# A new order of steps on all engines of a four-layer graph kernel, with fewer products of zeros

**Trace summary.** One profiled execution on the slowest core, in us unless ns is written; L12 is line 12 of the kernel. 1 busy time (PEld: TensorE's weight loads), 2 busy tenths in 40 slices (PEclk: granted clock), 3 DMA queues, 4 the chain that ended last, 5 costly groups with the idle time before them and its releaser, 6 DMA issues. The chain is left out here.

```text
span 186.6 us, 4526 instructions; the slowest of 8 cores (183.7 to 186.6 us)
## 1 busy us (share of the span) xinstructions
PE 177.4 (95%) x1427; PEld 152.5 (82%) x1427; DVE 150.2 (81%) x562; ACT 132.5 (71%) x431; POOL 96.4 (52%) x133
## 2 busy tenths in 40 slices
...
DMA packets 4982, 9.20 MB, mean 49 GB/s; under 512 B 608, under 2 KB 3424, under 8 KB 4576
## 3 DMA queue, kind: packets, MB, share of 16 engines
...
q10 hardware_dynamic: 288, 0.07, 0.2%
...
## 5 line engine op out<-in xcount | busy, mean ns | idle before, releaser
L978 ACT ACTIVATE probs<-probs,negtop 128x128 f32<-128x128 f32 x64 | 24.9, 404 | 2.5 <-DVE negtop L661 2.5
L661 DVE CUSTOM_DVE_ANT_0 probs<-bank,hide 128x128 f32<-128x128 f32 x96 | 21.6, 283 | 2.2 <-PE bank L1290 1.7
L477 POOL TENSOR_TENSOR probs<-probs,rsum 128x512 f32<-128x512 f32 x8 | 8.3, 1042 | 28.2 <-DVE rsum L768 28.2
L470 POOL TENSOR_TENSOR probs<-probs,rsum 128x512 f32<-128x512 f32 x16 | 16.4, 1043 | 5.2 <-DVE rsum L685 5.1
L1180 PE MATMUL bank<-wout_hi,headsT_hi 128*128 128x256 f32 x64 | 18.6, 291 | 0.0
L443 POOL TENSOR_TENSOR x_all<-x_all,rows 128x512 f32<-128x512 f32 x12 | 15.7, 1321 | 5.2 <-DVE hn L558 4.4
L1180 PE MATMUL bank<-wout_hi,headsT_lo 128*128 128x256 f32 x64 | 18.0, 281 | 0.0
L1180 PE MATMUL bank<-wout_lo,headsT_hi 128*128 128x256 f32 x64 | 18.0, 281 | 0.0
L546 DVE BATCH_NORM_STATS2 st<-x_all 128x6 f32<-128x256 f32 x32 | 12.3, 414 | 6.0 <-DMA x_all<-in_x 4.8
L1381 PE MATMUL bank<-probsT,whs 128*128 128x128 f32 x128 | 16.6, 277 | 0.0
L1381 PEld LDWEIGHTS bank<-probsT,whs 128*128 128x128 f32 x128 | 15.6, 191 | 0.8 <-DVE whs L762 0.2
...
## 6 DMA issues: line engine op xcount, KB each, us to landing
...
```

Source lines behind the costliest of these rows:

```text
L470: nc.gpsimd.tensor_tensor(probs0[:, p, r], probs0[:, p, r], rsum0[:, p, r, :].unsqueeze(2).broadcast_to([N, 4, N]), ALU.mult).then_inc(don ...
L661: return nc.vector.tensor_tensor_reduce(dst, src, hide, scale=-1.0, scalar=-HIDE, op0=ALU.add, op1=ALU.min, accum_out=negated_top)
L978: last = nc.scalar.activation(probs0[:, p, r, i, :], probs0[:, p, r, i, :], ACT.Exp, bias=negtop0[:, p, r, i:i + 1], scale=-1.0, accum_out ...
```

**Starting point.**

- time, median of 3 runs: 188.32 us (188.21 to 188.43)
- profiled execution, its own time: 188.35 us
- its span (slowest of 8 cores): 186.6 us
- TensorE busy: 177.4 us, 95%
- VectorE busy: 150.2 us, 81%
- ScalarE busy: 132.5 us, 71%
- GpSimd busy: 96.4 us, 52%
- TensorE idle, 10 to 15 us: 2.09 of 5.00 us
- TensorE idle, 55 to 175 us: 0

**Task.**

```python
h = jnp.maximum(_layernorm(x), 0.0)
q = split_heads(h @ Wq.T + bq); k = split_heads(h @ Wk.T + bk); v = split_heads(h @ Wv.T + bv)   # 8 heads of 32
scores = where(adj == 0, -inf, q @ k.T / sqrt(32)); x = x + softmax(scores) @ v @ Wo.T + bo
...
x = x + deg * (h @ Wi.T + b) + adj @ (h @ Wj.T)                   # layer 1
...
x = x + layernorm(ffn(out) + out)                                 # layer 2: 4 graph-attention heads, one output head, FFN
...
x = x + concat(softmax(leaky(e)) @ h3, h3)                        # layer 3
```

**Patch.** All four tables are written anew and KEEP_WARM goes from 20 products to 13. The functions stay as they are. On TensorE the q and k projections of group 0 stand together and the first scores come right behind the turn of group 1; on VectorE the scaling of bq goes from behind `h_lo:0` to behind the first moments; the last results come in the order of groups 1, 0, 3, 2 in place of 0 to 3. Some steps also change their engine (`norm.1:2` goes from GpSimd to VectorE).

```diff
-KEEP_WARM = (12, 8)
+KEEP_WARM = (9, 4)
...
     "tensor": """
-        warm.0@7 turn_h:0@0 turn_adj:0@1 warm.1@7 project_q:0@2 turn_h:1@3 project_k:0@4 bias0:0@5 turn_h:2@6
-        scores0:0@7012<turn_h:0,turn_adj:0,project_q:0 scores0.1:0 turn_h:3@4<project_k:0 project_k:1@3<turn_h:1
...
+        warm.0@6 turn_h:0@0 turn_adj:0@1 warm.1@6 project_q:0@2 project_k:0@3 turn_h:1@4 bias0:0@5
+        scores0:0@6701<turn_h:0,turn_adj:0 turn_h:2@2<project_q:0 scores0.1:0 turn_h:3@3<project_k:0 project_q:1@4<turn_h:1
...
     "vector": """
-        stats:0 moments:0 masks:0 norm:0 wqkv_lo:0 h_lo:0 bq:0 stats:1 moments:1 stats:2 norm:1 moments:2 stats:3 moments:3
-        norm:2 norm:3 h_lo:1 top0.1:0 bo_row:0 top0.2:0 late_masks:0 top0.3:0 h_lo:3 v:1 rsum0.2:0 top0:0 wf_rows:0 h_lo:2
...
-        moments.4:3 rsum4.1:0 norm.3:3 x3:1 rsum4.1:1 x3:0 norm.4:3 x3.1:0 top4:2 x3.1:1 top4.1:2 rsum4:2 rsum4.1:2 top4:3
-        top4.1:3 x3:2 rsum4:3 x3.1:2 rsum4.1:3 x3:3 x3.1:3""",
+        stats:0 moments:0 bq:0 masks:0 norm:0 wqkv_lo:0 h_lo:0 stats:1 moments:1 stats:2 moments:2 norm:1 stats:3 norm:2
+        moments:3 norm:3 h_lo:1 top0.2:0 bo_row:0 h_lo:2 top0:0 top0.1:0 v:1 rsum0.2:0 h_lo:3 k:1 rsum0:0 top0.3:0 rsum0.1:0
+        late_masks:0 top0.3:1 wf_rows:0 probsT0.2:0 rsum0.3:0 top0:1 top0.1:1 top0.2:1 rsum0.3:1 k:2 w3_f_in:0 rsum0:1 b1:0
...
+        top4.1:2 rsum4:0 top4:3 x3:0 rsum4.1:2 rsum4:3 top4.1:3 top4:2 x3.1:2 x3:3 rsum4.1:3 rsum4:2 x3.1:3 x3:2""",
     "scalar": """
-        wqkv_hi:0 wqkv_hi.1:0 h_hi:0 wqkv_hi.2:0 adjT:0 q:0 h_hi:1 woT_hi:0 k:0 w1_hi:0 h_hi:2 h_hi:3 exp0.1:0 k:1 exp0.2:0
...
+        wqkv_hi:0 wqkv_hi.1:0 h_hi:0 wqkv_hi.2:0 adjT:0 q:0 woT_hi:0 k:0 h_hi:1 w1_hi:0 h_hi:2 h_hi:3 exp0.2:0 q:1 exp0:0
...
     "gpsimd": """
-        rstd:0 wqkv_lo.1:0 wqkv_lo.2:0 rstd:1 rstd:2 rstd:3 woT_lo:0 w1_lo:0 bias:0 bias:2 bias:3 bias:1 probs0.2:0
...
+        rstd:0 wqkv_lo.1:0 wqkv_lo.2:0 rstd:1 rstd:2 rstd:3 woT_lo:0 w1_lo:0 bias:2 bias:3 probs0.2:0 bias:0 probs0.1:0
...
```

More of the change, by code:

```diff
@@ L50 @@
     "tensor": """
-        warm.0@7 turn_h:0@0 turn_adj:0@1 warm.1@7 project_q:0@2 turn_h:1@3 project_k:0@4 bias0:0@5 turn_h:2@6
-        scores0:0@7012<turn_h:0,turn_adj:0,project_q:0 scores0.1:0 turn_h:3@4<project_k:0 project_k:1@3<turn_h:1
-        project_q:1@0<scores0.1:0 project_v:1@5<bias0:0 project_v:0@1<scores0.2:0 wh_f:0@3<project_k:1
-        project_q:3@2<scores0.3:0 scores0:1@0457<project_q:1,turn_h:3,project_v:1,scores0:0 scores0.1:1 turn0.2:0@3<wh_f:0
-        project_k:2@6<turn_h:2 turn0:0@1<project_v:0 project_q:2@7<scores0.3:1 turn0.1:0@5<scores0.2:1
@@ L56 @@
[L56 to L100, removed]
@@ L101 @@
-        attend4:3@7<turn4:2 attend4.1:3@6<turn4.1:2""",
-    "vector": """
-        stats:0 moments:0 masks:0 norm:0 wqkv_lo:0 h_lo:0 bq:0 stats:1 moments:1 stats:2 norm:1 moments:2 stats:3 moments:3
-        norm:2 norm:3 h_lo:1 top0.1:0 bo_row:0 top0.2:0 late_masks:0 top0.3:0 h_lo:3 v:1 rsum0.2:0 top0:0 wf_rows:0 h_lo:2
[L105 to L110, removed]
-        norm.2:1 moments.1:3 top2.1:0 rsum2:0 own1:2 rsum2.1:0 own1.1:2 h_lo.2:1 x1:2 stats.2:2 moments.2:2 factors2:1
-        h_lo.1:3 heads_elu:0 whs:1 heads_elu.1:0 heads_lo:0 top2:1 heads_lo.1:0 own1.1:3 h_lo.2:2 whs.1:1 rsum2:1 top2.1:1
-        own1:3 probsT2:1 x1:3 rsum2.1:1 heads_elu.3:0 factors2:2 heads_elu.2:0 whs.2:1 stats.2:3 heads_lo.2:0 moments.2:3
-        heads_lo.3:0 top2:2 norm.2:3 whs:2 top2.1:2 rsum2:2 heads_elu.1:1 h_lo.2:3 rsum2.1:2 heads_lo.1:1 factors2:3
-        heads_elu.3:1 heads_lo.3:1 wh2_f:0 top2:3 wh2_f.1:0 heads_elu:1 wh2.1:0 whs.2:3 rsum2:3 heads_lo:1 top3:0 whs.3:3
-        rsum3:0 heads_elu.2:1 top2.1:3 heads_lo.2:1 top3.1:0 heads_elu.1:2 rsum3.1:0 heads_elu:2 heads_lo.1:2 heads_lo:2
-        wh2_f:1 wh2:1 rsum2.1:3 heads_elu.3:2 heads_elu.2:2 heads_lo.3:2 whs:3 top3:1 probsT2.1:3 heads_lo.2:2 out_elu:0
-        rsum3:1 out_elu.1:0 wh2_f.1:1 heads_elu:3 heads_lo:3 heads_elu.1:3 heads_elu.2:3 heads_lo.1:3 heads_lo.2:3
-        heads_elu.3:3 wh2_f:2 wh2:2 top3.1:1 heads_lo.3:3 out_elu:1 rsum3.1:1 wh2_f.1:2 top3:2 wh2.1:2 rsum3:2 wh2_f:3
-        top3.1:2 rsum3.1:2 out_elu.1:1 top3:3 y_stats:0 y_moments:0 y_norm:0 y_stats.1:0 rsum3:3 y_moments.1:0 y_norm.1:0
-        stats.3:0 y_stats:1 moments.3:0 y_moments:1 x2.1:0 y_norm:1 stats.4:0 norm.3:0 moments.4:0 y_stats.1:1 out_elu.1:2
-        y_moments.1:1 out_elu:2 y_norm.1:1 stats.3:1 moments.3:1 norm.4:0 wh2_f.1:3 x2.1:1 stats.4:1 moments.4:1 top3.1:3
-        y_stats:2 y_moments:2 rsum3.1:3 norm.4:1 y_norm:2 y_stats.1:2 x2:2 y_moments.1:2 stats.3:2 out_elu:3 moments.3:2
-        y_norm.1:2 out_elu.1:3 x2.1:2 stats.4:2 moments.4:2 norm.3:2 top4:0 y_stats:3 y_moments:3 rsum4:0 y_norm:3 top4:1
-        y_stats.1:3 y_moments.1:3 x2:3 rsum4:1 stats.3:3 y_norm.1:3 moments.3:3 x2.1:3 top4.1:0 stats.4:3 top4.1:1
-        moments.4:3 rsum4.1:0 norm.3:3 x3:1 rsum4.1:1 x3:0 norm.4:3 x3.1:0 top4:2 x3.1:1 top4.1:2 rsum4:2 rsum4.1:2 top4:3
-        top4.1:3 x3:2 rsum4:3 x3.1:2 rsum4.1:3 x3:3 x3.1:3""",
@@ L128 @@
-    "scalar": """
-        wqkv_hi:0 wqkv_hi.1:0 h_hi:0 wqkv_hi.2:0 adjT:0 q:0 h_hi:1 woT_hi:0 k:0 w1_hi:0 h_hi:2 h_hi:3 exp0.1:0 k:1 exp0.2:0
-        q:1 exp0.3:0 exp0:0 wh_hi:0 q:3 k:2 exp0.2:1 q:2 exp0.1:1 wout_hi:0 exp0:1 probsT0.2:1 att0T:0 exp0.3:1 exp0:2
-        exp0.3:2 exp0.2:2 probsT0:1 exp0.1:2 att0T:1 probsT0.3:2 h_hi.1:0 exp0.2:3 probsT0.2:2 exp0.3:3 mj.1:0 v:3 exp0.1:3
-        mj:0 att0T:2 exp0:3 h_hi.1:1 probsT0.2:3 probsT0.3:3 wf_hi:0 probsT0.1:3 mj:1 mj.1:1 h_hi.2:0 att0T:3 whs.1:0
-        h_hi.1:2 leaky2:0 leaky2.1:0 whs:0 exp2:0 mj:2 exp2.1:0 mj.1:2 h_hi.2:1 whs.2:0 probsT2:0 whs.3:0 probsT2.1:0
-        h_hi.1:3 heads_exp:0 heads_exp.1:0 heads_hi:0 whs.3:1 leaky2:1 heads_hi.1:0 mj.1:3 h_hi.2:2 exp2:1 leaky2.1:1 mj:3
-        exp2.1:1 heads_exp.3:0 heads_hi.3:0 heads_exp.2:0 heads_hi.2:0 whs.3:2 leaky2.1:2 leaky2:2 probsT2.1:1 exp2:2 whs.2:2
-        heads_exp.1:1 h_hi.2:3 exp2.1:2 heads_hi.1:1 probsT2:2 heads_exp.3:1 heads_hi.3:1 leaky2:3 wh2:0 heads_exp:1 exp2:3
-        heads_hi:1 leaky3:0 probsT2.1:2 whs.1:3 heads_exp.2:1 exp3:0 probsT2:3 leaky2.1:3 heads_hi.2:1 leaky3.1:0
-        heads_exp.1:2 probs3:0 whs.1:2 exp3.1:0 heads_exp:2 probs3.1:0 heads_hi.1:2 heads_hi:2 exp2.1:3 heads_exp.3:2
-        heads_exp.2:2 probsT3:0 heads_hi.3:2 probsT3.1:0 heads_hi.2:2 leaky3:1 out_exp.1:0 exp3:1 out_exp:0 out_b:0 probs3:1
-        wh2.1:1 ffn_relu:0 heads_exp:3 probsT3:1 heads_hi:3 heads_exp.1:3 heads_exp.2:3 heads_hi.1:3 ffn_relu.1:0
-        heads_hi.2:3 heads_exp.3:3 heads_hi.3:3 leaky3.1:1 out_exp:1 exp3.1:1 probs3.1:1 probsT3.1:1 leaky3:2 exp3:2 probs3:2
-        leaky3.1:2 wh2:3 exp3.1:2 probsT3:2 out_exp.1:1 leaky3:3 probs3.1:2 out_b.1:1 ffn_relu:1 exp3:3 probs3:3 ffn_relu.1:1
-        probsT3.1:2 out_exp.1:2 out_exp:2 probsT3:3 out_b.1:2 out_b:2 ffn_relu:2 wh2.1:3 ffn_relu.1:2 leaky3.1:3 exp3.1:3
-        probs3.1:3 h_T3:0 h_T3:1 probsT3.1:3 out_exp:3 h4:0 out_exp.1:3 h4:1 out_b.1:3 ffn_relu:3 ffn_relu.1:3 h_T3.1:0
-        leaky4:0 exp4:0 leaky4:1 h_T3.1:1 exp4:1 h4.1:0 h_T3.1:2 h_T3:2 h4.1:1 probsT4:1 leaky4.1:0 leaky4.1:1 exp4.1:0
-        probsT4:0 exp4.1:1 probsT4.1:0 h4:2 probsT4.1:1 h4.1:2 leaky4:2 h_T3:3 leaky4.1:2 h_T3.1:3 exp4:2 h4:3 exp4.1:2
-        h4.1:3 leaky4:3 probsT4:2 probsT4.1:2 leaky4.1:3 exp4:3 exp4.1:3 probsT4:3 probsT4.1:3""",
@@ L148 @@
-    "gpsimd": """
-        rstd:0 wqkv_lo.1:0 wqkv_lo.2:0 rstd:1 rstd:2 rstd:3 woT_lo:0 w1_lo:0 bias:0 bias:2 bias:3 bias:1 probs0.2:0
-        probs0.1:0 probs0:0 probs0.3:0 wh_lo:0 probs0.2:1 probs0.1:1 wout_lo:0 probs0.3:1 probs0:1 probs0:2 rstd.1:0
-        probs0.3:2 probs0.2:2 bias.1:0 probs0.1:2 probs0.2:3 rstd.1:1 probs0.3:3 bias.1:1 probs0.1:3 probs0:3 rstd.2:0
-        bias.2:0 rstd.1:2 norm.1:2 bias.1:2 rstd.2:1 bias.2:1 probs2:0 rstd.1:3 probs2.1:0 norm.1:3 rstd.2:2 bias.1:3
-        norm.2:2 bias.2:2 probs2:1 probs2.1:1 rstd.2:3 bias.2:3 probs2:2 probs2.1:2 probs2:3 probs2.1:3 out_b.1:0 out_b:1
-        y_rstd:0 x2:0 y_rstd.1:0 rstd.3:0 y_rstd:1 x2:1 rstd.4:0 y_rstd.1:1 rstd.3:1 norm.3:1 rstd.4:1 y_rstd:2 y_rstd.1:2
-        out_b:3 x3_right:0 x3_right:1 rstd.3:2 rstd.4:2 norm.4:2 y_rstd:3 y_rstd.1:3 x3_right.1:0 x3_right.1:1 rstd.3:3
-        rstd.4:3 x3_right:2 x3_right.1:2 x3_right:3 x3_right.1:3""",
+        warm.0@6 turn_h:0@0 turn_adj:0@1 warm.1@6 project_q:0@2 project_k:0@3 turn_h:1@4 bias0:0@5
@@ new lines @@
+        scores0:0@6701<turn_h:0,turn_adj:0 turn_h:2@2<project_q:0 scores0.1:0 turn_h:3@3<project_k:0 project_q:1@4<turn_h:1
+        project_v:1@0<scores0.2:0 project_k:1@5<bias0:0 project_q:2@2<turn_h:2
+        scores0:1@6470<scores0:0,project_q:1,scores0.1:0,project_v:1 scores0.1:1 turn0.2:0@3<turn_h:3 wh_f:0@5<project_k:1
+        project_v:3@1<scores0.3:0 project_q:3@2<project_q:2 project_k:2@0<scores0.3:1 w3_f:0@5<wh_f:0
+        ffn_colsum:0@3<turn0.2:0 turn0.3:0@6<scores0:1 turn0:0@4<scores0.1:1
@@ new lines @@
```

(72 more changed lines are left out.)

27 lines of the change are left out of this document (added).

**Estimate beforehand.** VectorE, ScalarE and TensorE were taken to hold the kernel in turns from 10 to 55 us, then TensorE without idle time to 175 us. 188.3 - 3.3 (front) + 1.2 (stores) = 186.2 us, range 184.0 to 188.4.

**Effect.** The edit cost 1.5% of the run time.

The new order takes 191.27 us (median of 4, 190.43 to 191.62) against 188.37 us before: 1.0149 of it, 95% interval 1.0115 to 1.0183. It is slower by 2.9 us. The profiled execution of the new kernel is the fastest of its four.

The account below looks back on a forecast made before the run.

Parts of the forecast that it names:

- the front: Kernel start, before the dense TensorE stretch: first maxima about 3.5 us earlier, about 3.3 us of it reaching that stretch.
- the stores: Kernel end: SyncE stores in group order 0 to 3, so four follow the last result, three more, plus 1.2 us.
- The hole on TensorE: TensorE, front: 2.09 us standing for normalised group 1, to be filled by k projection of group 0, about 1.4 us.
- The seven zero products: TensorE, front: zero products taken out, about 1.6 us, mostly gated by normalisation, so counted at 0.6 us.
- The scaling of bq: VectorE, front: 1.25 us beside GpSimd, about 0.2 before the masks, bringing statistics of group 1 forward by a microsecond.
- I put the first maxima near 17, a gain of about 3.5 us.: VectorE, front: row maxima, begun at 20.65 us before, start near 17 us once the overlapping savings are taken together.
- 3.3 of it to reach the dense stretch: TensorE without idle time, 55 to 175 us: starts about 3.3 us earlier, as maxima, exponentials and scores move along.
- The clock: TensorE, front: granted clock at 0.50 for 2.6 us before the first maxima, about 1.3 us lost.
- The way to the other side: Slower case: k behind late woT cast, clock falling again, middle order wasteful, stores plus 1.2 us: 189.4 us; slower 0.16.
- Two readings of the tables: Front: new order puts group 0's first scores before other groups' projections; ScalarE's k now stands behind the cast of woT.

**Why the prediction was wrong.**

The forecast was 186.2 us: 3.3 us off at the front, 1.2 us on for the stores. Measured were 191.27 us, 2.9 us more than before. "First maxima" are VectorE's row maxima of the first scores, the first step of the softmax.

- **Main cause, in two parts.** Four stores wait behind the last result in place of one: with the stores in the order of the results and nothing else changed, the new kernel took 189.42 us, 1.0062 of the kernel before in place of 1.0149. And VectorE's normalisation of group 3, which stands ahead of the first maxima in its order, is held by GpSimd: 3.70 us on five of eight cores in place of 1.67. That took back the gain at the front, and TensorE, which waits for the same group, then showed a clock of about 0.5 for some 3 us on some of these cores. Between the slowest cores of the two profiled executions the first maxima come 0.4 us earlier, the way from there to the last result is 1.4 us longer, and the end behind it 1.1 us longer. With that normalisation put into a form that does not contend (without its factor rstd) as well, the kernel took 187.22 us, 0.9945 of the kernel before. No run that computes every step came out ahead of the kernel before: with the stores in order and GpSimd's long subtraction for w1 moved behind a later step, the normalisation took 1.67 us on all cores, yet the time was 188.61 us (1.0031), as the way from the first maxima to the last result was 1.5 us longer.
- **The hole on TensorE**, its wait for group 1 with a projection of group 0 still to do. That k of group 0 would fill it was right: the wait went from 2.09 to 0.89 us and the first scores from 19.41 to 15.50 us. The seven zero products, counted at 0.6 us, came out so too: TensorE's first turn started at 7.91 us in place of 8.54.
- **The scaling of bq**, placed earlier on VectorE. Right: 1.25 us became 0.14, and the statistics of group 1 started at 9.95 us in place of 11.58.
- **"I put the first maxima near 17, a gain of about 3.5 us."** This step failed. Scores were taken for the last condition of the maxima, since VectorE had waited 1.73 us for them before. With the scores complete at 17.48 us the last condition was VectorE's own order: it still had group 3 to normalise, and those instructions were stuck behind GpSimd until 19.69 us, with the low part of group 1 (0.68 us) behind them. The maxima came at 20.22 us, 0.4 us early. The sign was there to be seen: the normalisation already took 1.67 us for work that takes 0.74 elsewhere, and by the cores on which it stayed at 1.67 us it took no more because GpSimd waited 1.24 us for ScalarE's cast of w1. Bringing k forward brought that cast forward and closed the gap.
- **"3.3 of it to reach the dense stretch"**, the stretch from 55 us on in which TensorE has no idle time. The passing on was right: from first maxima to last result every core takes 163.3 to 164.0 us in both kernels where the clock does not fall to about 0.5 behind the maxima. There was almost no gain to pass on. With the contention gone the latest core's maxima came at 18.1 us (stores as in the new kernel) and 18.6 us (stores in order) in place of 20.8, so the gain would have been 2.2 to 2.7 us, not 3.5.
- **The clock.** The forecast counted the fall before (2.6 us at 0.50, 1.3 us lost) as saved. It moved instead: of the cores on which TensorE stood for group 3 it fell to about 0.5 behind the maxima on two of five in the profiled execution, and on four of four in the one with the stores put right, 1.4 us each. With the wait gone it did not fall there, with the same 13 zero products. But it fell later on one core: 0.51 from 33.6 to 37.0 us on the slowest core of the run in which the normalisation alone was changed. Whether the seven missing products have a part in that was not tested.
- **The stores.** The mechanism was right, the term mis-sized: 1.2 us forecast, 1.6 us measured, and again 1.6 us when the old kernel alone was given four late stores (189.99 us).
- **The way to the other side** named the late load of woT, a fall of the clock and the stores, at 189.4 us. ScalarE did wait 1.88 us for woT, yet the scores came in time. The wait that mattered, VectorE behind GpSimd, was not in it.
- **Two readings of the tables.** The forecast calls it new that the first scores stand ahead of other groups' projections and that k of group 0 stands behind the cast of woT on ScalarE. Both were so in the kernel before. New is that the turn of group 2 moved behind the first half of the scores, and a step of group 1 from ahead of the cast to behind k. The second is in no term of the sum; how much of the 3.5 us hung on the first the forecast does not say.
